# A second table of tiles built in one piece, and the first outputs copied ahead of the logarithms

## What was changed

On ScalarE, iteration 1 copies the outputs of iteration 0 (`take_outputs`) before it loads the functions of the logarithm and takes its own two logarithms, where every other iteration still copies them afterwards. On VectorE, the five pieces of the second table are taken from between the other instructions of iteration 1 and stand in one piece behind its second magnitude, which is now directly behind the fourth relu.

```diff
@@ ScalarE, tiles(T, par)
                 if t_in(T, 0, NTG - 1):
                     take_x(T + 1, 0)
+                if T == 1:
+                    take_outputs(0, 0, 0)
+                    take_outputs(0, 0, 1)
                 if first:
 
                     act.preload_act_table_set("natural_log")
...
                     logarithm(T, par, 1)
-                if last:
+                if last and T > 1:
                     take_outputs(T - 1, 1 - par, 0)
                     take_outputs(T - 1, 1 - par, 1)
@@ VectorE, tiles(T, par)
                 if T == 0:
                     tiles_used()
-                if T == 1:
-                    tiles_left()
                 if last:
                     whole_turns(T - 1, 1 - par, 1)
                     whole_turns_off(T - 1, 1 - par, 1)
                     hidden(T - 1, 1 - par, 0)
-                if T == 1:
-                    first_rows()
                 if first:
                     magnitude(T, par, 0)
                     relu(T, par, 2)
...
-                if T == 1:
-                    experts_of_tiles(NT2)
                 if last:
                     hidden(T - 1, 1 - par, 1)
-                if T == 1:
-                    passed(NT2, jump)
                 if first:
                     relu(T, par, 3)
+                    magnitude(T, par, 1)
                 if T == 1:
+                    tiles_left()
+                    first_rows()
+                    experts_of_tiles(NT2)
+                    passed(NT2, jump)
                     rows_from_end()
                     write_experts(NT1, NT2)
-                if first:
-                    magnitude(T, par, 1)
```

## What the kernel has to compute

```python
scores = jnp.einsum('btd,nd->btn', x, router_w) + router_bias
topv, topi = jax.lax.top_k(scores, 2)
weights = jax.nn.softmax(topv, axis=-1)
mag = jnp.einsum('td,ndh->tnh', fx, bank_mag)
freq = jnp.einsum('td,ndh->tnh', fx, bank_freq)
hidden = jnp.tanh(mag) * jnp.cos(jax.nn.softplus(freq) + 0.1 + bank_phase[None, :, :])
out_all = jnp.einsum('tnh,nhd->tnd', hidden, bank_down)
# the two chosen experts' outputs, weighed, rms-normed, added to x
```

## Baseline

| | before |
|---|---|
| median of three runs | 368.46 us |
| profiled execution, its own time | 368.14 us |
| its span | 366.4 us |
| busy: TensorE matmul, VectorE | 252.6 us (69%), 275.3 us (75%) |
| busy: ScalarE, GpSimd | 225.0 us (61%), 233.1 us (64%) |
| chain that ended last, GpSimd's output scatters (L1303) | 10% of the span |

### Its profile

The page is one execution under the profiler, slowest core; times in us unless marked ns, Lnnn a source line. Parts: engine busy times, 40 slices in busy tenths (PEclk is TensorE's granted clock), DMA queues, the critical chain, the costliest instruction groups (busy, mean ns, idle before and its releaser), DMA issues.

```text
span 366.4 us, 11684 instructions
## 1 busy us (share of the span) xinstructions
PE 252.6 (69%) x4171; PEld 231.7 (63%) x4171; DVE 275.3 (75%) x744; ACT 225.0 (61%) x454; POOL 233.1 (64%) x224
## 2 busy tenths in 40 slices
PE   0069878787889879649867699899898897510000
PEld 0058767776777768548867698899797796510000
DVE  6168986987787688852799979989988989601971
ACT  1126464764565656416884899999899899321750
POOL 0166336287878687756875658858888878872344
PEclk9999998998796988966989899999999999665555
DMA  8723765677674852465772648577687686104996
GB/s 265 170 65 96 205 174 176 182 214 208 195 213 133 232 170 98 142 206 166 244 242 96 202 157 257 152 277 231 191 280 210 212 305 187 33 29 137 232 209 110
DMA packets 66520, 66.89 MB, mean 183 GB/s; under 512 B 7551, under 2 KB 47777, under 8 KB 66464
## 3 DMA queue, kind: packets, MB, share of 16 engines
q1 hardware_dynamic: 58688, 55.54, 50.8%
q0 software_dynamic: 7776, 10.61, 11.4%
HBM read 31.30 MB, written 14.39 MB: 125 GB/s over the span
## 4 chain that ended last, share of the span: by engine, by line
PE 34%; issue 17%; POOL 13%; DVE 11%; DMA 11%; SPq 7%; ACT 6%; POOLq 0%; DVEq 0%; ACTq 0%
POOL expert_outputs L1303 10%; PE ps L475 9%; PE ps L575 5%; DMA ca<-expert_outputs 5%; PE ps L455 4%; PE ps L584 3%; PE ps L493 3%; PE ps L447 2%; PE ps L446 2%; PE ps L508 2%; DMA expert_outputs<-rowb,xt 2%; PE ps L489 1%; SPq L391 1%; DMA xt<-routed_rows 1%; DMA xa<-in_x 1%
## 5 line engine op out<-in xcount | busy, mean ns | idle before, releaser
L575 PE MATMUL ps<-xtT,wst 128*128 128x128 f32 x640 | 83.2, 288 | 9.2 <-ACT turned L713 3.8
L1268 POOL DMA_INDIRECT routed_rows<-rowb,slots x64 | 67.6, 1057 | 34.1 <-issue 27.2
L575 PEld LDWEIGHTS ps<-xtT,wst 128*128 128x128 f32 x640 | 78.9, 202 | 11.7 <-ACT masked L713 5.1
L629 ACT COPY turned<-ps 32x128 f32<-32x128 f32 x128 | 32.8, 256 | 47.3 <-PE ps L447 45.9
L584 PE MATMUL ps<-wdn,hb 128*128 x320 | 41.4, 289 | 10.4 <-DVE hb L1146 9.0
L584 PEld LDWEIGHTS ps<-wdn,hb 128*128 128x128 f32 x320 | 39.2, 203 | 12.5 <-issue 12.5
L475 PE MATMUL ps<-turned 128*128 128x128 f32 x256 | 41.0, 310 | 6.8 <-issue 6.4
L1245 POOL TENSOR_TENSOR rstd<-ve,halfneg 128x8 f32<-128x8 f32 x11 | 18.5, 1681 | 36.8 <-DVE ve L833 22.0
L475 PEld LDWEIGHTS ps<-turned 128*128 128x128 f32 x256 | 35.4, 214 | 8.4 <-issue 6.9
L1303 POOL DMA_INDIRECT expert_outputs<-rowb,xt x24 | 29.2, 1218 | 10.0 <-issue 7.0
L1109 DVE SCALAR_TENSOR_TENSOR ca<-ps,phT 128x512 f32<-128x512 f32 x40 | 27.3, 682 | 10.7 <-PE ps L575 9.5
(11 more groups left out here) (141 smaller groups left out, 619.0 us busy)
## 6 DMA issues: line engine op xcount, KB each, us to landing
wst<-wmf SPq DMA_DIRECT2D x80, 256.0 KB
turned<-in_v_blocks SPq DMA_DIRECT2D x32, 256.0 KB, 3.2
xt<-routed_rows SPq DMA_DIRECT2D x48, 66.0 KB
xa<-in_x SPq DMA_DIRECT2D x8, 256.0 KB, 3.4
masked<-in_ctx SPq DMA_DIRECT2D x16, 128.0 KB, 3.8
cs<-in_ctx SPq DMA_DIRECT2D x32, 64.0 KB, 3.4
masked<-expert_outputs SPq DMA_DIRECT2D x8, 256.0 KB, 3.4
ca<-expert_outputs SPq DMA_DIRECT2D x8, 256.0 KB, 3.7
```

The costliest lines, as they stand in the source:

```text
L575: mm = pe.matmul(ps[:, 2 * q + k, (2 * i + c) * P:(2 * i + c + 1) * P], wst[p][:, w:w + P], xtT[h][:, (2 * q + i) * P:(2 * q + i + 1) * P] ...
L629: ins = act.copy(qT[i][rows, g * P:(g + 1) * P], PQ[rows, :])
L1268: pool.indirect_dma_start(xg, bass.IndirectOffsetOnAxis(ap=slots[R % 2][:, c:c + 1], axis=0), rowbs[R % 2][:, c * ROW:(c + 1) * ROW], None ...
```

## Timing with the edit

Change in run time: +1.0%.

The change makes the kernel slower by about 1%: 372.51 us (median of 20 runs, 368.32 to 378.37) against 369.97 us (20 runs, 365.8 to 376.03), ratio 1.0104 with a 95% interval of 1.0071 to 1.0137, which is some 3.8 us. The prediction was 369.0 us, at most 372.0. Ratios leave out executions over 1.5% above the fastest of their kernel, so they differ somewhat from the quotients of the medians, and as the profiled execution of the changed kernel (374.47 us) is such a slower one, only its stretch around iteration 2 is compared in microseconds. The first experiment shows the same stretch once more.

What follows compares the result with a forecast made beforehand. The prediction took VectorE as the limit where the change acts, with iteration 2 hanging on it. The end moves with VectorE: 368.46 + 0.8, less a little slack, near 369.0 us, between 366.3 and 372.0 us.

Steps and rivals of the forecast that it cites:

- VectorE sets the start of iteration 2, and the change delays it by 0.8 us: VectorE, iteration 1 into 2: no idle time before, gets two small costs, so iteration 2 starts some 0.8 us later.
- idle time ahead of the fourth relu: VectorE, iteration 1: the fourth relu must wait for the fourth tanh's end at 193.20, work ends near 192.8: 0.4 us idle.
- the table itself: VectorE, second table: its links, now without large instructions between them, follow one another and cost an estimated 0.4 us.
- ScalarE's wait of 4.75 us goes, and nothing comes of it: ScalarE, iteration 1: the 4.75 us wait for the second magnitude goes; logarithms done near 200.5, before VectorE leaves the table.
- The outputs of iteration 0 go out 4 us sooner, and the gain ends at the next scatters: GpSimd: iteration 0's scatters come about 4 us earlier; the next already waited 2.95 us for ScalarE's copy, which isn't earlier.
- the sum: End of the kernel: 368.46 us plus VectorE's 0.8 us delay, less a little slack, near 369.0 us.
- The end moves with the loop, so 368.5 + 0.8: Tail: GpSimd, without waits from 298.16 us, is released by the copy at the loop's pace; 368.46 + 0.8, near 369.0 us.
- the longer idle time: TensorE ahead of iteration 2: idles about 5.5 us in place of 3.0, named in the strongest way to a slower kernel.
- three slow groups, 4.5 us, 373 us in all: TensorE, behind its longer idle time: lower clock, 16 instructions 3.43 us not 1.95; slower by over 2% given 0.06.
- The copies on ScalarE are harmless: ScalarE, iteration 1: iteration 0's copies come about 6 us earlier; both logarithms still done near 200.5, before VectorE leaves the table.

Runs made afterwards that it cites:

- The first experiment: Only VectorE's part of the change (table in one piece, outputs copied behind the logarithms as before) against the kernel before: 370.84 us (4 runs), ratio 1.0128.

## Review

### Why the prediction was wrong

**The main cause.** TensorE's clock. The table in one piece moves VectorE's share of iteration 1's down projections ahead of the table and the start of iteration 2 behind it. TensorE so finishes early, idles 6.5 us where it idled 3.0, and then works at half clock (granted clock 0.50): its next two groups of matmuls (8 each, 16 records in the trace) took 3.78 and 3.72 us, against 3.43 and 2.05 before and 2.05 each at full clock. Between ScalarE's load of functions in iteration 1 and its copy of iteration 1's outputs the changed kernel took 3.46 us more, of which 1.00 us is VectorE's and 2.46 us are TensorE's matmuls at the lower clock. With matmuls of no use put into that idle time and nothing else altered, the clock stayed full, the outputs were copied 3.84 us sooner, and the changed kernel's ratio to before fell from 1.0104 to 1.0026 (0.9982 to 1.0069). Over all runs the median of the mean granted clock was 0.881 before, 0.870 with the change, and 0.887 with the change and the filling. The Trainium skill, in "TensorE: Matmul & The Clock Gate", Part 1, has a gate that lowers TensorE's clock from 2.4 to 1.2 GHz when the engine has been idle. The traces agree with the two levels, granted clocks of 1.00 and 0.50, and with the cause: the clock was at 1.00 in the last matmuls ahead of the gap of 6.52 us and at 0.50 in the first ones behind it.

**VectorE sets the start of iteration 2, and the change delays it by 0.8 us.** Right, a little short: ScalarE's first tanh of iteration 2 came 1.00 us later (21.88 us after its load of functions in iteration 1, 20.88 before). 0.36 us of it are idle time ahead of the fourth relu, foreseen as 0.4. The rest is the table itself: 7.33 us from its first start to the start of what follows it, in one piece, and 6.67 us when its five pieces in the timeline of before are added up, so 0.66 us where 0.4 were estimated.

**ScalarE's wait of 4.75 us goes, and nothing comes of it.** Right: in the trace of the changed kernel the logarithms were done at 201.54, VectorE left the table at 203.23, and ScalarE waited 3.62 us for the relu behind that.

**The outputs of iteration 0 go out 4 us sooner, and the gain ends at the next scatters.** Right as far as it goes: counted from the load of functions, the first of them went out 4.7 us sooner, and nothing came of it. But GpSimd's wait ahead of the next ones was 11.14 us and not 2.95: these 4.7 us, and 3.46 us by which ScalarE's copy of iteration 1's outputs came later, which the sum had put at 0.8.

**The end moves with the loop, so 368.5 + 0.8.** This sum is the step that failed. It took everything between VectorE's start of iteration 2 and the copy of iteration 1's outputs as unchanged, and so put the clock at nothing, where the traces have 2.46 us for it. The prediction had worked out the longer idle time (about 5.5 us, measured 6.52) and named the slow matmuls behind it, but only as the way in which the forecast could fail: three slow groups, 4.5 us, 373 us in all. That price was too high, as one of the groups was slow already before, and 373 us, though only 1.2% slower, lay above the upper end of its own range, 372.0. The kernel before already had a group at 3.43 us behind 3.0 us of idle time; the longer idle time belonged in the likeliest case. The sum had 0.8 us where the traces have 3.46 us from the load to the copy and the times some 3.8 us. That a shift at the copy reaches the end was right as far as shown: in four kernels on one chip the time from the copy to the last scatter was 118.2 to 118.7 us, whether the copy came after 31.9 or 36.2. The traces of the kernel before and of the changed one have 114.7 and 116.3 us there, and what sets these apart isn't shown.

**The copies on ScalarE are harmless.** True only together with the moved table. With the copies moved alone the kernel took 373.14 us, ratio 1.014 (1.0054 to 1.0226): ScalarE waited 4.13 us for the second down projection with both logarithms behind it, and the first tanh came 1.34 us late. Some 0.4 us of that are the down projection itself, which took 2.47 us and not 2.05 as the clock had fallen already there. The clock was low again in iteration 2, behind 2.73 us of idle time, and the copy of iteration 1's outputs came 2.72 us late. With the table moved alone the kernel took 370.84 us, ratio 1.0128 (1.0068 to 1.0189), which is all of the loss; the change as a whole isn't worse than that.

**What stays open.** The kernel before with its 3 us filled had the clock back and was 0.8 us ahead at the copy, but not faster (ratio 1.0038, 0.9999 to 1.0077). In the profiled execution of that kernel the clock had fallen earlier, at a place where the trace of before has it full: the second down projection of iteration 1 and the group behind it took 2.55 and 3.12 us and not 2.05 and 1.95, with the same program and the same wait up to there. So the clock explains most of the difference between the two kernels, while how much the kernel before usually loses to it isn't shown, nor how the clock of single executions comes to differ. It isn't shown either what makes the middle of that ratio lie above 1.

### What to carry to other kernels

When a reordering lets one engine finish early and has the next stage start later, add up the idle time that TensorE gets between the two, and look at what the groups behind such a gap took in the profile of before: a gap that grows from 3 to 6.5 us isn't free even if TensorE isn't the bottleneck. Price that in the sum, not in a side remark. Here small work of the limiting engine was better left between its large instructions, where it also spread what that engine hands to others (with the table in one piece and nothing else changed, ratio 1.0128). And a test for the clock is cheap: matmuls whose result nobody reads, in the gap. Read it in the times and clocks of many executions, as the place where the clock falls differs from one to the next.

### What the runs showed of the hardware

The low clock doesn't go by the length of the last gap alone, and not by the program alone either. Behind 2.25 us of idle time, with the same instructions up to there, two groups took 2.05 and 1.95 us in one execution, 2.55 and 3.12 in another, 2.47 and 3.20 in a third. Behind 2.73 us of idle time the third group began at full speed and the clock fell within it (third group 2.64, fourth 3.78 us); behind 3.02 us it was low at the start of the third group and full again within it (3.43, then 2.05 us); behind 6.5 us it was low for both groups, over 8 us, in two traces. After a gap of 2.8 us in iteration 1 two groups took 5.47 us together, in each of the six traces (5.46 or 5.47), where two such groups took 3.91 at full clock (the kernel before, at 220.55 us). And the links of a chain of small VectorE instructions (128x16 elements and less) cost little in this kernel: mostly about 0.2 us from one start to the next, and the whole table of 17 instructions took 7.33 us.
